# A six-stage transformer kernel: each stage's first inputs loaded ahead of its weights, the weights split where they are used, and one stage's weights loaded in the stage ahead

**Profile.** One profiled execution on the slowest core, in us unless ns is written; L12 is line 12 of the kernel. 1 busy time (PEld: TensorE's weight loads), 2 busy tenths in 40 slices (PEclk: granted clock), 3 DMA queues, 4 the chain that ended last, 5 costly groups with the idle time before them and its releaser, 6 DMA issues. The chain is left out here.

```text
span 4571.5 us, 68948 instructions
## 1 busy us (share of the span) xinstructions
PE 3957.4 (87%) x24992; PEld 3214.5 (70%) x24992; DVE 2567.7 (56%) x5804; ACT 1771.1 (39%) x4451; POOL 2498.9 (55%) x2090
## 2 busy tenths in 40 slices
PE   5899987899698989989995699679888875999999
PEld 4777775798466666666663588567777754999998
DVE  4666665333378777787776566456666642121121
ACT  3666664332122222222222233246666643333332
POOL 2666665111288888888887466347777761111110
PEclk9999999999789988888886799889999987999999
DMA  4444443222445454444444322244444422000000
GB/s 120 113 122 121 117 117 91 86 87 67 108 112 137 119 132 121 123 137 119 130 113 103 101 65 67 78 103 112 116 110 117 112 72 95 19 28 19 29 19 19
DMA packets 312930, 431.54 MB, mean 94 GB/s; under 512 B 69808, under 2 KB 217776, under 8 KB 312592
## 3 DMA queue, kind: packets, MB, share of 16 engines
q1 hardware_dynamic: 305680, 401.96, 33.5%
q0 software_dynamic: 6912, 25.17, 1.4%
HBM read 267.64 MB, written 58.72 MB: 71 GB/s over the span
## 5 line engine op out<-in xcount | busy, mean ns | idle before, releaser
L1292 POOL TENSOR_TENSOR C_V<-C_S,C_rT 128x1024 f32<-128x1024 f32 x256 | 551.8, 2156 | 128.4 <-DVE C_S L1228 127.7
L657 POOL TENSOR_SCALAR A_s<-A_s,A_rsum 128x256 f32<-128x256 f32 x512 | 466.7, 928 | 234.6 <-DVE A_rsum L631 232.6
L657 POOL TENSOR_SCALAR E_s<-E_s,E_rsum 128x256 f32<-128x256 f32 x512 | 470.5, 935 | 227.2 <-DVE E_rsum L631 227.2
L1925 DVE TENSOR_TENSOR F_hp_lo<-F_h,F_hp_hi 128x512 fp32r<-128x512 f32 x128 | 88.5, 692 | 495.9 <-ACT F_hp_hi L1900 495.8
L455 ACT ACTIVATE E_s<-E_s,E_smin 128x256 f32<-128x256 f32 x512 | 256.2, 501 | 209.0 <-DVE E_smin L545 199.7
L455 ACT ACTIVATE A_s<-A_s,A_smin 128x256 f32<-128x256 f32 x512 | 256.1, 501 | 209.0 <-DVE A_smin L545 198.4
L1228 DVE TENSOR_TENSOR_SCAN C_S<-bank,C_K 128x512 f32<-128x512 f32 x256 | 311.3, 1216 | 40.2 <-POOL C_K L1302 25.6
L1217 DVE TENSOR_TENSOR C_V<-C_V,vbank 128x1024 f32<-128x1024 f32 x256 | 308.7, 1206 | 29.9 <-DMA C_V<-act_vT 29.9
L1302 POOL TENSOR_TENSOR C_K<-C_V 128x508 f32<-128x508 f32 x256 | 272.9, 1066 | 61.6 <-DVE C_V L1217 61.6
L954 PE MATMUL bank<-C_V,C_gather 128*32 128x256 f32 x2048 | 187.8, 432 | 90.7 <-DVE C_yT L1236 64.7
L545 DVE CUSTOM_DVE_ANT_0 E_s<-vbank,E_mb 128x256 f32<-128x256 f32 x512 | 194.5, 417 | 68.3 <-PE vbank L350 68.2
(11 more groups left out here) (390 smaller groups left out, 12457.6 us busy)
## 6 DMA issues: line engine op xcount, KB each, us to landing
C_V<-act_vT SPq DMA_DIRECT2D x256, 512.0 KB
A_Qs<-A_QKp_hi SPq DMA_DIRECT2D x128, 128.0 KB, 2.5
A_Ks<-A_QKp_hi SPq DMA_DIRECT2D x128, 128.0 KB, 2.5
E_Ks<-E_QKp_hi SPq DMA_DIRECT2D x128, 128.0 KB, 2.5
E_Qs<-E_QKp_hi SPq DMA_DIRECT2D x128, 128.0 KB, 2.6
A_raw<-in_ctx SPq DMA_DIRECT2D x16, 512.0 KB, 4.0
A_whole<-in_xT SPq DMA_DIRECT2D x16, 512.0 KB, 5.2
A_Qs<-A_QKp_lo SPq DMA_DIRECT2D x64, 128.0 KB, 2.6
```

Of the source, the lines that this page charges most:

```text
L657: POOL.tensor_scalar(sm[h % NS][:, t, :], sm[h % NS][:, t, :], rsum_t[:, t, h:h + 1], None, ALU.mult).then_inc(*normed.inc())
L1292: POOL.tensor_tensor(Vk[N % NV][:, :, :].rearrange("p j (t e) -> p j t e", e=2), Sx[N % NX][:, :, :, None].broadcast_to([P, JQ, TP, 2]), r ...
L1925: DVE.tensor_tensor(hp[n % NH][1][:, :, :], hf[n % 2][:, :, :], hp[n % NH][0][:, :, :].bitcast(F32), ALU.subtract).then_inc(*lo_h.inc())
```

**Starting point.**

| engine | busy us | share of the span |
|---|---|---|
| PE (TensorE matmuls) | 3957.4 | 87% |
| DVE (VectorE) | 2567.7 | 56% |
| POOL (GpSimd) | 2498.9 | 55% |
| ACT (ScalarE) | 1771.1 | 39% |

**Computes.**

```python
# A: x = x + tanh(gate) * (softmax(mask(scale * (x Wq^T)(LN(ctx) Wk^T)^T)) (LN(ctx) Wv^T)) Wo^T    16 heads
# B: x = x + alpha * softmax((x Wq^T)(ctx Wk^T)^T / sqrt(512)) (ctx Wv^T) Wo^T                    one wide head
# C: time mix: xa = LN(x); sx = shift(xa) - xa; five mixes xk, xw, xv, xr, xg of xa and sx
#    s = k v^T + w * s over the 256 tokens, y = r (u * k v^T + s), z = groupnorm(y) * silu(xg Wg^T)
# D: channel mix: x1 = x + z Wo^T; xc = LN(x1)
#    x = x1 + sigmoid(xr2 Wfr^T) * (relu(xk2 Wfk^T)^2 Wfv^T)
# E: attention like A, 16 heads, with biases: q from LN(x), k and v from ctx
# F: MLP: x = x + gelu(LN(x) fc_w + fc_b) proj_w + proj_b,  fc_w 512x2048, proj_w 2048x512
```

**Change tried.** In A and E, D and F, SyncE issues the first batch's loads first and the weights' behind them. The splits are calls in the instruction lists of ScalarE and VectorE: the first one, two or three before the first turn that uses them, the others at given steps of the first turn. TensorE waits for each weight where it first uses it. In A and E the staging tiles are parts of the tiles that later hold the softmax. In D and F they are tiles of their own, which stay allocated. F loads its weights in the order in which they are used, an fc quarter and a proj quarter in turn. The nine weights of time mix get tiles that live from stage B on, and their loads are issued in B behind the load for its fourth batch. The weights of B itself are loaded as before.

```diff
+        def streamed_weights(ctx, ph, names, stage, wlo, scales={}):
+
+            wld, whi = sig.two(f"{ph}_wld"), sig(f"{ph}_whi")
+            ws = [pair(ctx, f"w_{name}", [P, KC, D]) for name, _ in names]
+
+            def load(i):
+                if i >= 2:
+                    SP.wait_ge(*wlo(i - 1))
+                SP.dma_start(stage[i % 2], names[i][1].rearrange("(c p) n -> p c n", p=P)).then_inc(*wld[i % 2].inc())
+
+            def high(i):
+                ACTE.wait_ge(*wld[i % 2](i // 2 + 1))
+                ACTE.activation(ws[i][0][:, :, :], stage[i % 2], ACT.Copy, scale=scales.get(names[i][0], 1.0)).then_inc(*whi.inc())
+
+            def low(i):
+                DVE.wait_ge(*whi(i + 1))
+                DVE.scalar_tensor_tensor(ws[i][1][:, :, :], stage[i % 2], scales.get(names[i][0], 1.0),
+                                         ws[i][0][:, :, :].bitcast(F32), ALU.mult, ALU.subtract).then_inc(*wlo.inc())
+
+            return ws, load, high, low
+
         def finish(st):
...
                     nvec = 6
-                wq, wk, wv, wo = load_weights(ctx, ph, [(w, d[w]) for w in ws], wlo, {ws[0]: -scale})
+                NS, NPT = 4, 6
+                smw, pTw = tile(ctx, f"{ph}_s", [P, NS, NT * T]), tile(ctx, f"{ph}_pT", [P, NPT, NT * T])
+                order = (0, 1, 2, 3) if first else (1, 0, 2, 3)
+                loaded, load_weight, split_high, split_low = streamed_weights(
+                    ctx, ph, [(ws[i], d[ws[i]]) for i in order], [smw[:, 0:KC, :], pTw[:, 0:KC, :]], wlo, {ws[0]: -scale})
+                wq, wk, wv, wo = [loaded[i] for i in order]
                 ready = sig(f"{ph}_ready")
...
                 mb = both(ctx, tile, f"{ph}_mb", [P, T])
-                NS, NPT = 4, 6
-                sm = [tile(ctx, f"{ph}_s{i}", [P, NT, T]) for i in range(NS)]
+                sm = [smw[:, i, :].rearrange("p (t k) -> p t k", t=NT) for i in range(NS)]
                 smin_t = tile(ctx, f"{ph}_smin", [P, NT, H])
...
                 rsum_t = tile(ctx, f"{ph}_rsum", [P, NT, H])
-                pT = [tile(ctx, f"{ph}_pT{i}", [P, NT, T]) for i in range(NPT)]
+                pT = [pTw[:, i, :].rearrange("p (t q) -> p t q", t=NT) for i in range(NPT)]
                 oTp = pair(ctx, f"{ph}_attT", [P, KC, T])
...
                 HG = P // HD
+                SPLIT_AT = {(-1, SLOTS - 1): (0, 1), (0, 8): (2,), (0, 9): (3,)}
...
                 def sp_program():
-                    SP.wait_ge(*wlo(4))
-                    SP.wait_ge(*vec(nvec))
-
                     def stack(f, to, which, lo, done):
...
                             SP.dma_start(whole[:, :, :], features(d["xT"] if first else d["ctxT"], p)).then_inc(*ld_oth.inc())
+                        if c < 0:
+                            for i in range(4):
+                                load_weight(i)
                         if 0 <= c < B:
...
                 def pe_program():
-                    PE.wait_ge(*wlo(4))
-
                     def scores(b, h):
...
                                 PE.wait_ge(*lo_o(2 * f + 2))
+                                if f == 0:
+                                    PE.wait_ge(*wlo(1))
                             if f:
...
                                 PE.wait_ge(*lo_a(2 * f + 2))
+                                if f == 0:
+                                    PE.wait_ge(*wlo(2))
                             half_T(wA, aTp, c2, 0, fb[c2])
...
                             PE.wait_ge(*loA(2 * f + 1 + t))
+                            if f == 0 and t == 0:
+                                PE.wait_ge(*wlo(3))
                             proj_N(fb[t], wv, aTp if first else otherp, t, 0, 2, last=False)
...
                             PE.wait_ge(*(out(2 * o + 1) if t else lo_t(2 * o + 2)))
-                            if o and t == 0:
-                                PE.wait_ge(*out(2 * o))
+                            if t == 0:
+                                PE.wait_ge(*(out(2 * o) if o else wlo(4)))
                             proj_N(xb, wo, oTp, t, 0, 2, last=False)
...
                                 split_other(c + 1)
+                            for i in SPLIT_AT.get((c, s), ()):
+                                split_high(i)
                 def dve_program():
-                    DVE.wait_ge(*wlo(4))
                     DVE.wait_ge(*vec(nvec))
...
                                 prepare(c + 1, s)
+                            for i in SPLIT_AT.get((c, s), ()):
+                                split_low(i)
                 def pool_program():
-                    POOL.wait_ge(*wlo(4))
                     POOL.wait_ge(*vec(nvec))
...
-        def time_mix(x_in, z_out):
+        def time_mix_weights(ctx):
+
+            wts = sig.dma("C_wts", True)
+            names = [("maa_w1", d["L2_xattn_maa_w1"]), ("maa_w2a", d["L2_xattn_maa_w2"][0:P, :]),
+                     ("maa_w2b", d["L2_xattn_maa_w2"][P:NMIX * DM, :]), ("Wv", d["L2_WvT"]), ("td_w1", d["L2_xattn_td_w1"]),
+                     ("td_w2", d["L2_xattn_td_w2"]), ("Wk", d["L2_WkT"]), ("Wr", d["L2_WrT"]), ("Wg", d["L2_WgT"])]
+            tiles = []
+            for name, src in names:
+                p = min(src.shape[0], P)
+                tiles.append(tile(ctx, f"w_{name}", [p, src.shape[0] // p, src.shape[1]]))
+
+            def load():
+                for t_, (name, src) in zip(tiles, names):
+                    SP.dma_start(t_[:, :, :], src.rearrange("(c p) n -> p c n", p=min(src.shape[0], P))).then_inc(*wts.inc())
+
+            return load, tiles, wts
+
+        def time_mix(x_in, z_out, weights, wts):
...
             with ctx:
-                vec, wts, halved, consts = sig.dma("C_vec"), sig.dma("C_wts"), sig("C_halved"), sig("C_consts")
+                vec, halved, consts = sig.dma("C_vec"), sig("C_halved"), sig("C_consts")
                 ln_w, ln_b, maa_x, stack, decay, u, gn_w, gn_b = [
...
-                def plain(name, src):
-                    rows_, cols = src.shape
-                    p = min(rows_, P)
-                    t_ = tile(ctx, f"w_{name}", [p, rows_ // p, cols])
-                    SP.dma_start(t_[:, :, :], src.rearrange("(c p) n -> p c n", p=p)).then_inc(*wts.inc())
-                    return t_
-
-                w1 = plain("maa_w1", d["L2_xattn_maa_w1"])
-                w2a = plain("maa_w2a", d["L2_xattn_maa_w2"][0:P, :])
-                w2b = plain("maa_w2b", d["L2_xattn_maa_w2"][P:NMIX * DM, :])
-                wv, td1, td2 = plain("Wv", d["L2_WvT"]), plain("td_w1", d["L2_xattn_td_w1"]), plain("td_w2", d["L2_xattn_td_w2"])
-                wk, wr, wg = plain("Wk", d["L2_WkT"]), plain("Wr", d["L2_WrT"]), plain("Wg", d["L2_WgT"])
+                w1, w2a, w2b, wv, td1, td2, wk, wr, wg = weights
                 DVE.wait_ge(*vec(8))
...
                 def sp_program():
-                    SP.wait_ge(*vec(8))
-                    SP.wait_ge(*wts(9))
-
                     def front(f):
...
                         SP.dma_start(x[b % NXB][:, :, :], tokens(x_in, b)).then_inc(*ld_x[b % NXB].inc())
+                        if b == NXB:
+                            load_next()
...
                 ln_w, ln_b, fk, fr = [columns(ctx, "L2_xattn_" + n, vec) for n in ("ln2_w", "ln2_b", "ffn_maa_k", "ffn_maa_r")]
-                wo, wfk, wfr, wfv = load_weights(ctx, "D", [(n, d[f"L2_{n}T"]) for n in ("Wo", "Wfk", "Wfr", "Wfv")], wlo)
+                stage = [ctx.enter_context(nc.sbuf_tensor(f"D_stage{i}", [P, KC, D], F32, side="right")) for i in range(2)]
+                (wo, wfk, wfr, wfv), load_weight, split_high, split_low = streamed_weights(
+                    ctx, "D", [(n, d[f"L2_{n}T"]) for n in ("Wo", "Wfk", "Wfr", "Wfv")], [t_[:, :, :] for t_ in stage], wlo)
                 zT = tile(ctx, "D_zT", [P, KC, T])
...
                 def sp_program():
-                    SP.wait_ge(*wlo(4))
-                    SP.wait_ge(*vec(4))
                     for b in range(B):
...
                         load_column0(xcT[b % 2], b, 0, ld_prev[b % 2])
+                        if b == 0:
+                            for i in range(4):
+                                load_weight(i)
                 def pe_program():
-                    PE.wait_ge(*wlo(4))
                     def passes_T(bank, w, xT, c2, with_lo):
...
                             PE.wait_ge(*lo_z(f + 1))
+                            if f == 0:
+                                PE.wait_ge(*wlo(1))
                             for t in range(NT):
...
                             PE.wait_ge(*lo_kk(v + 1))
+                            if v == 0:
+                                PE.wait_ge(*wlo(4))
                             for t in range(NT):
...
                             PE.wait_ge(*hi_mk(m + 1))
+                            if m == 0:
+                                PE.wait_ge(*wlo(3))
                             for c2 in range(2):
...
                     split_z(0)
+                    split_high(0)
```

(65 more changed lines are left out.)

**Predicted.** TensorE's idle stage starts, waiting for weights, were taken to set the end. Savings of 16 + 18 + 14 + 16 + 34 = 98 us, less about 3 for time mix's weights, gave 4479 us, range 4463 to 4499.

**Effect.** Change in run time: -2.3%.

The changed kernel takes 4465.31 us, the median of 4 runs (4461.88 to 4473.01), against 4571.43 us (4562.8 to 4579.18) for the kernel before: ratio 0.9771, 95% interval 0.9748 to 0.9793. The forecast was 4479 us with a range of 4463 to 4499. The measured gain is 106 us, 11 more than the 95 forecast.

A forecast was written before the change was run, and what follows sets the result against it.

The forecast's parts named there:

- That stage starts lie on the path to the end: Starts of five stages: TensorE idles 33.5 to 56.5 us there and is busy nine tenths elsewhere, so they set the end.
- The first weight delayed by 4.5 us by the inputs ahead of it: Changed stage starts: the first batch's loads, about 1 MB, go ahead and delay the first weight by an estimated 4.5 us.
- The attentions, 16 us each: First and last attention: first low half delayed to 17 us against a start of 33.5 in the first; 16 us saved each.
- Channel mix, 14 us: Channel mix start: low half ends at about 2536 against a start at 2551.4; with splits inside the first turn, 14 us.
- The MLP, 34 us: MLP start: first low half at about 3789 against first product at 3828.1, 39 us, less 5 in the first turn.
- Time mix, 18 us: Time mix start: x load issued at 1150.3 instead of 1168.5, without nine weights ahead of it; 18 us saved.
- 3 us lost in the wide attention: Wide attention: about 3 us given back for loading time mix's weights, nearly 5 MB, in its middle.

**Why the prediction was right, and where its terms were off.**

**The main cause.** TensorE stood idle at the start of each changed stage until every weight had been loaded (and, but for time mix, split), and only then was the first batch asked for. In the two attentions, channel mix and the MLP it now starts when one weight is there, and the others come in under its work. With the inputs still ahead but all splits back in front of the first product, the kernel took 4529.7 us, against 4465.3 with the change and 4567.9 to 4571.4 without: 64 us of the 106 (67 by the ratios) hang on starting with one weight. Moving time mix's weights into the stage ahead was worth 17 us when done alone (4551.1 for 4567.9, interval 11 to 26). With all splits put back in front and the inputs still loaded first, the two attentions, channel mix and the MLP kept 16 us of the 83 that they had gained.

**That stage starts lie on the path to the end: right.** The forecast of 95 us (4479 us) took the idle starts of five stages as time on the path. PE's idle time there fell by 104.6 us, and the profiled span by 107.1 us. The nearness of the two is in part luck. The two attentions, channel mix and the MLP got 83.0 us shorter for 86.8 us at their starts, so they gave back 3.8, and time mix, whose length varies, was 23.8 shorter for 17.8 at its start.

**The first weight delayed by 4.5 us by the inputs ahead of it: right in three stages, not in the MLP.** VectorE's first split began 5.0 us later in the first attention (15.27 us for 10.26), 3.9 in channel mix and 4.3 in the last attention. In the MLP it began 7.1 us later, because ScalarE makes the batch's parts before the weight's. The forecast had the first low part 6.7 us later there (3789 for 3782.3), which its 4.5 us don't give and for which it named no second term; it ended 7.6 us later. The Trainium skill, "DMA: Bandwidth & Descriptors", section "Queues, rings and completion order", says that each DMA engine consumes its descriptors in ring order. The trace agrees: the first attention's weight, issued behind 1 MB of inputs, came later by these 5.0 us.

What the inputs gain by going first depends on what lies behind them. With two weights put ahead of the inputs again, TensorE's wait grew by 5.4 us in the MLP, which has statistics, normalization, transposes and two splits between its load and its first product, and by 2.3 to 3.5 us in each of the attentions and channel mix, where only a split lies between them; the whole took 4482.9 us, 17.6 more than with the change.

**The attentions, 16 us each: right mechanism, 2 us short.** They gained 17.8 and 18.3. PE's start came 15.8 and 16.8 us earlier, and the two splits in the first turn cost nothing that shows. Where the other 1.5 to 2 us come from isn't shown. In the last attention TensorE's busy time for the same instructions also fell, from 683.1 to 678.2 us.

**Channel mix, 14 us: 3 too many.** The forecast took 16 us at the start, and the wait there did fall by 16.1; but it took the splits in the first turn at only 1 to 2 us. VectorE's list has two 2.3 us low parts between the statistics and their use, and the first transposes wait behind them, 10.3 us for 6.5. With these two put behind the normalization the wait was 6.5 us again and the stage took 406.9 us for 410.2. With all four splits ahead of the first turn it was 6.5 us too. So the mis-sized term is the price of splits between the statistics and their use: they lengthened the wait by 3.8 us. Of the 3.3 us of the stage a part may be the clock.
**The MLP, 34 us: right, 2 short.** 39 us at the start minus 5 in the first turn was forecast. The two waits at the start fell by 38.1 us and the stage by 36.1, so the first turn gave back 2 and not 5: eight weights in the order of use came in behind one 46 us turn with a single further wait of 0.7 us. Done alone, this part gave the same stage length, 766.8 us, and the whole took 4523.9 for 4567.9.

**Time mix, 18 us, and 3 us lost in the wide attention: the first right, the second wrong.** The first load of time mix is issued right behind its vectors and the transposes come 17.8 us earlier, with the whole change and with this part alone. The stage of the profile was 23.8 us shorter, but the other 6 can't be told from chance: with unchanged old code the stage took 1374.5 us in one execution and 1362.8 in another. The nine loads cost the wide attention nothing that shows (352.1 us for 352.4, and 352.0 with this part alone), where 3 us had been given for them. The Trainium skill, "DMA: Bandwidth & Descriptors", section "Rules for kernel authors", gives the rule: issue the DMA early, compute, and wait on its semaphore late. The trace agrees here, at the length of a stage, as no wait in the profile of the changed kernel is ended by one of time mix's weights.

**What was short.** Of the 12 us between the 95 forecast and the 107 of the two profiles, 6 are time mix beyond its start, which its variation covers, 3 the loss in the wide attention that did not come, 6 the attentions and the MLP, less 3 in channel mix.

**Left open.** Why time mix's length moves by 12 to 19 us between executions of the same code isn't shown. The profiles give a lead. TensorE's busy time for the same 6208 matmuls goes with the length: with the new code 1162.8, 1182.4, 1183.4, 1188.4 and 1199.4 us busy in stages of 1340.3, 1346.3, 1350.7, 1354.3 and 1359.6 us, and the granted clock was 0.86 in the shortest and 0.84 in the longest. What moved the clock isn't shown.

**What to carry to other kernels.**

Where a stage begins with a preparation of several weights, look at what its first product needs: one weight and one batch. Let each consumer wait for the weight that it uses, put the transfers in the order of need (an input with a long chain behind it first), and put preparation steps in an engine's list behind what the next engine is waiting for, since they cost time there (here two of 2.3 us lengthened the wait by 3.8). A stage whose weights need no preparation can have them loaded in the stage ahead, if there is space and that stage's transfers have slack; here it cost that stage nothing that shows. Before a few microseconds are put down to a change, compare a stage whose code is the same in both traces: one of the six stages here varied by more than most of the effects in question.

**What the runs showed that was not expected.**

Where its code is the same, a stage repeats closely from execution to execution: the wide attention took 351.6 to 352.4 us in seven profiles, the MLP 766.7 to 766.9 in the three profiles that have its part of the change as it is and 802.8 to 803.3 in the two without, the last attention, the least steady of the rest, 826.4 to 831.1. Time mix does not: 1340.3 to 1359.6 us over five profiles of the same code, more than all the others together. The nearly 5 MB of weights in the wide attention, at a time when that stage loads 1 MB per turn of 18 us, lengthened it by nothing that can be seen.
